# Perceiver layer on one core: bf16 halves in the expert product, 64-wide scan tiles with the first half finished early, and a reordered start

## The diff under test

In the expert stage the hidden values and W2 are split into a bf16 high and low part (ScalarE makes the high part of the hidden values, GpSimd the low part and both parts of W2), and the down product becomes three bf16 products. Each half's down product is placed in the middle of the next half's up products. In the state-space stage the decay, gain and mix tiles keep only the 64 columns of a token's own batch, the D * xs term becomes a product with a diagonal matrix that opens the PSUM group, and the first four tiles are gated, projected and normalised while the last four are scanned. The square sum of y is summed over both channel halves on TensorE instead of GpSimd. ScalarE's root table is loaded ahead, and one vT copy stands between the gelus. At the start two query products go ahead of the maxima, the value products of batch 2 are made before the loop, and keys are made ahead of the second maxima of a step.

```diff
--- before.py
+++ after.py
+SPARE_FIRST += [("q", 1, 0), ("q", 1, 1)]
+SPARE_LATER = [("q", 1, 2), ("q", 1, 3)] + [("v", 1, 0), ("v", 1, 1), ("q", 2, 0), ("q", 2, 1), ("v", 1, 2),
                ("v", 1, 3), ("q", 2, 2), ("q", 2, 3)] + [("k", 2, c) for c in range(4)]
...
-    order += [("m", 0, u) for u in range(16)] + [("t", 0, 0)]
+    order += [("m", 0, u) for u in range(16)] + [("t", 0, 0), ("v", 2, 0), ("v", 2, 1)]
     for i in range(B):
         for k in range(NK):
-            order += [("m",) + unit for unit in units_at(i, k)]
-            if k in V_STEPS and i + 2 < B:
+            order += [("m",) + unit for unit in units_at(i, k)[:1]]
+            if k in V_STEPS and 0 < i < B - 2:
                 order += [("v", i + 2, V_STEPS.index(k))]
+            order += [("k",) + half for half in keys_at(i, k)]
+            order += [("m",) + unit for unit in units_at(i, k)[1:]]
             if k == turn_step(i) and i + 1 < B:
                 order += [("t", i + 1, 0)]
-            order += [("k",) + half for half in keys_at(i, k)]
             order += [what for what in tail_at(i, k) if what[0] != "w" and what[2] == 0]
     return order
...
-                if u < 12:
+                if u < 10:
                     make_spare(SPARE_LATER[u])
+                elif u >= 12:
+                    make_spare(SPARE_LATER[u - 2])
             pe.wait_ge(s_nident, 16)
             turn_max(0)
-            for what in SPARE_LATER[12:]:
-                make_spare(what)
+            for half in range(2):
+                vals(2, half)
...
+            def skipped(h2):
+
+                if h2:
+                    pe.wait_ge(s["bcc"], 4)
+                else:
+                    pe.wait_ge(s["conv"], 6)
+                pe.wait_ge(s["silu"], 4 * h2 + 2)
+                for b in range(2):
+                    for c in range(2):
+                        pe.matmul(y_out(h2, b, c), keep.skip[:, c, :],
+                                  xbc[:, c, half(h2)].rearrange("p (t b q) -> p t b q", b=2, q=LQ)[:, :, b, :],
+                                  start=(c == 0), stop=False, skip_group_check=True)
+
+            def state(t):
+                pe.wait_ge(s["mix"], t + 1)
+                pe.wait_ge(s["dtx"], t + 1)
+                for h in range(MH):
+                    r = 64 * (h % 2)
+                    for b in range(2):
+                        rows = slice(LQ * b, LQ * b + LQ)
+                        last = pe.matmul(y_out(t // 4, b, h // 2)[r:r + 64, t % 4, :],
+                                         dtx[rows, t, 64 * h:64 * h + 64], mix[rows, t, h, :],
+                                         start=False, stop=True, skip_group_check=True)
+                if t % 4 == 3:
+                    last.then_inc(s["ya"], 1)
+
+            def project_out(h):
+                pe.wait_ge(s["mix"], 4 * h + 4)
+                pe.wait_ge(s["yc"], 2 * h + 2)
+                for t in range(4 * h, 4 * h + 4):
+                    for c in range(2):
+                        pe.matmul(ps[:, CB_SLOT, tok(t)], y[:, c, tok(t)], wout_n[:, c, :],
+                                  start=(c == 0), stop=(c == 1))
+                pe.wait_ge(s["ysq"], 2 * h + 2)
+                for t in range(4 * h, 4 * h + 4):
+                    for c in range(2):
+                        last = pe.matmul(bank(RMS_BANK[h])[:, t:t + 1], y_sq[:, c, tok(t)], ones[:],
+                                         start=(c == 0), stop=(c == 1))
+                last.then_inc(s["out"], 1)
 
             pe.wait_ge(s["zsil"], 1)
             overlap(0)
@@ -1208,37 +1269,28 @@
...
             turn_x(1)
+            pe.wait_ge(s["ones"], 1)
+            skipped(0)
             spread(2)
+            turn_x(2)
+            turn_x(3)
             overlap(1)
+            state(0)
+            state(1)
...
+            state(2)
+            state(3)
+            turn_x(4)
+            turn_x(5)
+            skipped(1)
+            state(4)
+            state(5)
+            turn_x(6)
+            turn_x(7)
+            project_out(0)
+            for t in range(6, NT):
+                state(t)
+            project_out(1)
 
...
+            def scan(c):
+                dve.wait_ge(s["bcc"], c + 1)
                 dve.tensor_tensor_scan(gain[:, c % 2, :], decay_all[:, c % 2, :],
                                        delta[:].rearrange("p c q -> p (c q)"), 0.0,
                                        ALU.mult, ALU.add).then_inc(s["scan"], 1)
+
+            def mixed(c):
+
                 if c % 2 == 0:
...
-                    dve.tensor_tensor(mix[:, t, :, :], gain[:, c % 2, half(t % 2)].rearrange(
-                        "p (h q) -> p h q", h=MH), ps[:, CB_SLOT, tok(t)].unsqueeze(1).to_broadcast([P, MH, P]),
-                        ALU.mult).then_inc(s["mix"], 1)
+                    dve.tensor_tensor(mix[:, t, :, :], gain[:, c % 2, 256 * (t % 2):256 * (t % 2) + 256].rearrange(
+                        "p (h q) -> p h q", h=MH), cb_out(t).unsqueeze(1).to_broadcast(
+                        [P, MH, LQ]), ALU.mult).then_inc(s["mix"], 1)
                 for t in (2 * c, 2 * c + 1):
                     dve.wait_ge(s["xt"], t + 1)
                     dve.tensor_tensor(dtx[:, t, :].rearrange("p (h c) -> p h c", h=MH),
                                       pt[:, t % 2, 0:2 * P].rearrange("p (h c) -> p h c", h=MH),
                                       dt[:, t, :].unsqueeze(2).to_broadcast([P, MH, 64]),
                                       ALU.mult).then_inc(s["dtx"], 1)
-            dve.wait_ge(s["zsil"], 4)
-            for h in range(2):
+
+            def gated(h):
+                dve.wait_ge(s["zsil"], 2 * h + 2)
                 dve.wait_ge(s["ya"], h + 1)
                 for c in range(2):
-                    count(dve.scalar_tensor_tensor(out=y[:, c, half(h)], in0=xbc[:, c, half(h)],
-                                                   scalar=vecs[:, V_D + c:V_D + c + 1],
-                                                   in1=ps[:, YA_SLOT[h], half(c)], op0=ALU.mult, op1=ALU.add))
-                    settle()
-                    dve.tensor_tensor(y[:, c, half(h)], y[:, c, half(h)], zg[:, c, half(h)],
-                                      ALU.mult).then_inc(s["yc"], 1)
-
-            dve.wait_ge(s["u"], NT)
-            for h in range(2):
+                    def by_batch(buf):
+                        return buf[:, c, half(h)].rearrange("p (t b q) -> p b t q", b=2, q=LQ)
+
+                    got = ps[:, YA_SLOT[h], :].rearrange("p (b c t q) -> p c b t q", b=2, c=2, q=LQ)[:, c]
+                    dve.tensor_tensor(by_batch(y), got, by_batch(zg), ALU.mult).then_inc(s["yc"], 1)
+
+            def rms_request(h):
                 tiles = slice(4 * h, 4 * h + 4)
                 dve.wait_ge(s["out"], h + 1)
-                dve.tensor_scalar(rms[:, tiles], bank(6 + h)[:, tiles], 1.0 / 256, EPS,
+                dve.tensor_scalar(rms[:, tiles], bank(RMS_BANK[h])[:, tiles], 1.0 / 256, EPS,
                                   ALU.mult, ALU.add).then_inc(s["r"], 1)
                 dve.wait_ge(s["r"], 2 * h + 1)
                 dve.reciprocal(rms[:, tiles], rms[:, tiles]).then_inc(s["r"], 1)
-                if h:
-                    norm_apply(y1, 0, 3, rstd)
+
+            def joined(h):
+
                 dve.wait_ge(s["rq"], h + 1)
                 for t in range(4 * h, 4 * h + 4):
                     dve.scalar_tensor_tensor(out=y1[:, t, :], in0=ps[:, CB_SLOT, tok(t)], scalar=rms[:, t:t + 1],
                                              in1=u[:, t, :], op0=ALU.mult, op1=ALU.add).then_inc(s["y1"], 1)
                 dve.wait_ge(s["y1"], 4 * h + 4)
-                norm_request(y1, h)
+
+            scan(0)
+            mixed(0)
+            scan(1)
+            mixed(1)
+            scan(2)
+            gated(0)
+            mixed(2)
+            scan(3)
+            mixed(3)
+            rms_request(0)
+            gated(1)
+            dve.wait_ge(s["u"], NT)
+            joined(0)
+            norm_request(y1, 0)
+            rms_request(1)
+            norm_apply(y1, 0, 3, rstd)
+            joined(1)
+            norm_request(y1, 1)
             norm_apply(y1, 1, 4, rstd)
...
-            def finish(e, h, part):
+            def finish(e, h, par, part):
 
                 if part == 0:
-                    pe.wait_ge(s["hid"], e * 6 + (3 * h + 3 + 2))
-
+                    pe.wait_ge(s["lo"], e * 6 + (3 * h + 3 + 3))
                     pe.wait_ge(s["acc"], e * 2 + (h + 1))
+                    if h == 0:
+                        pe.wait_ge(s["w2s"], e * 2 + 2)
+                w_hi2, w_lo2 = of_expert(w2_hi, e), of_expert(w2_lo, e)
                 for t in (2 * part, 2 * part + 1):
+                    o = down[:, h, P * t:P * t + P]
                     for n in range(NH):
-                        last = pe.matmul(down[:, h, P * t:P * t + P], hid[:, h, n, P * t:P * t + P],
```

(172 more changed lines are left out.)

84 lines of the change are left out of this document (30 added, 54 removed).

## What the kernel has to compute

```python
x = x + xattn(layernorm(x), ctx)     # x (16, 64, 128), ctx (16, 1601, 128), 16 heads of 8
x = x + block(layernorm(x))          # mamba2, then an MLP with gelu, each with a residual
x = x + moe(layernorm(x))            # 8 experts, top 2 by distance

# mamba2: d_inner 256, state 64, 4 heads of 64
xBC = silu(causal_conv4(xBC));  dt = softplus(dt_raw + dt_bias)
h = exp(dt * A) * h + (dt * xs) outer B;  y = h . C + D * xs      # scan over 64 tokens
y = y * silu(z);  y = y * rsqrt(mean(y * y) + eps) * norm_w;  out = y @ out_proj
# moe, for every expert e, H = 342
h = silu(x @ Wg[e] + bg[e]) * (x @ W1[e] + b1[e])
out += we[:, e] * (h @ W2[e] + b2[e])
```

## The kernel as it stood

| what | value |
|---|---|
| median of 3 runs | 608.58 us (608.32 to 609.47) |
| the profiled execution | 609.61 us, span 607.8 us |
| PE / DVE / ACT / POOL busy | 88% / 70% / 59% / 42% |
| PE busy in 440 to 460 us | 14.74 us of 20, granted clock 0.66 |
| PE busy in 460 to 480 us | 16.57 us of 20, granted clock 0.91 |
| PE busy in 500 to 540 us | 39.73 us of 40, granted clock 1.00 |
| PE busy in 540 to 580 us | 40.00 us of 40, granted clock 1.00 |

### Its profile

One profiled execution on the slowest core, in us unless ns is written; L12 is line 12 of the kernel. 1 busy time (PEld: TensorE's weight loads), 2 busy tenths in 40 slices (PEclk: granted clock), 3 DMA queues, 4 the chain that ended last, 5 costly groups with the idle time before them and its releaser, 6 DMA issues. The chain is left out here.

```text
span 607.8 us, 17717 instructions
## 1 busy us (share of the span) xinstructions
PE 533.9 (88%) x7478; PEld 353.5 (58%) x7478; DVE 424.9 (70%) x754; ACT 358.3 (59%) x655; POOL 257.7 (42%) x137
## 2 busy tenths in 40 slices
PE   2795899999998899999999889977676979999997
PEld 1532655665565565566556556644465647777786
DVE  5174877888787788888878778347898565455454
ACT  4773476777677678777767759854813533233231
POOL 2694966658567467655854497022002000000000
PEclk9785899999999999999999889988758979999999
DMA  7794936965784684595557381011000000000001
GB/s 212 114 153 73 187 46 96 141 81 92 108 109 76 96 116 78 88 139 76 92 60 108 82 133 39 2 44 53 1 1 0 1 1 1 1 1 0 0 0 35
DMA packets 16405, 41.57 MB, mean 68 GB/s; under 512 B 3990, under 2 KB 6814, under 8 KB 16218
## 3 DMA queue, kind: packets, MB, share of 16 engines
q1 hardware_dynamic: 15592, 40.09, 40.2%
q10 hardware_dynamic: 740, 0.42, 0.2%
HBM read 19.70 MB, written 0.52 MB: 33 GB/s over the span
## 5 line engine op out<-in xcount | busy, mean ns | idle before, releaser
L880 DVE TENSOR_REDUCE half_max<-wide 128x2 f32<-128x802 f32 x256 | 241.7, 989 | 60.1 <-PE wide L570 56.4
L806 ACT ACTIVATE probs<-score 128x512 f32<-128x512 f32 (+1 forms) x416 | 225.8, 596 | 67.0 <-PE score L621 66.6
L641 PE MATMUL sums<-probs,values 128*32 128x192 f32 (+3 forms) x3328 | 133.4, 279 | 3.9 <-issue 3.9
L641 PEld LDWEIGHTS sums<-probs,values 128*32 128x32 f32 (+1 forms) x3328 | 87.2, 109 | 57.8 <-issue 27.3
L570 PE MATMUL wide<-k_stack,q_cur 48*128 48x401 bf16 x512 | 89.0, 346 | 8.8 <-issue 4.2
L621 PE MATMUL score<-q_cur,k_stack 50*128 50x128 bf16 (+1 forms) x1664 | 84.3, 221 | 12.0 <-ACT probs L806 5.0
L621 PEld LDWEIGHTS score<-q_cur,k_stack 50*128 50x128 bf16 (+1 forms) x1664 | 51.5, 96 | 43.5 <-issue 14.5
L1753 ACT ACTIVATE gate<-gu,gate_bias 114x512 f32<-114x512 f32 x48 | 32.9, 687 | 68.3 <-PE gu L1719 65.1
L405 POOL TENSOR_TENSOR ctx_hi<-ctx_in,one 128x1601 bf16<-128x1601 f32 x15 | 42.9, 2859 | 70.5 <-PE wide L492 61.7
L1838 DVE SCALAR_TENSOR_TENSOR hid_e<-gu,keep_bgu,gate 114x512 f32<-114x512 f32 x48 | 36.0, 751 | 51.9 <-ACT gate L1753 51.9
L417 POOL TENSOR_TENSOR k_hi<-k_full,one 128x1601 bf16<-128x1601 f32 x15 | 42.9, 2857 | 52.9 <-ACT k_full L788 38.6
(11 more groups left out here) (290 smaller groups left out, 725.4 us busy)
## 6 DMA issues: line engine op xcount, KB each, us to landing
k_stack<-k_hi SPq DMA_DIRECT2D x64, 204.0 KB, 6.4
ctx_in<-in_ctx SPq DMA_DIRECT2D x56, 200.1 KB, 6.2
k_stack<-k_lo SPq DMA_DIRECT2D x32, 204.0 KB, 8.6
ctx_in<-in_wgu SPq DMA_DIRECT2D x16, 171.0 KB, 4.4
keep_w<-in_w SPq DMA_DIRECT2D x1, 1368.0 KB
ctx_in<-in_ctx SPq DMA_DIRECT2D x1, 800.5 KB, 8.4
keep_x<-in_x SPq DMA_DIRECT2D x1, 512.0 KB, 6.8
out<-keep_x SPq DMA_DIRECT2D x2, 256.0 KB, 2.3
```

The costliest lines, as they stand in the source:

```text
L641: last = pe.matmul(sums[32 * g:32 * g + 32, first * LQ:(first + heads) * LQ], values[0:m, n, k, VW * g + 2 * c:VW * g + 2 * c + 32], probs ...
L806: nc.scalar.activation(probs[0:m, step % NPROB, :].rearrange("r (g p c) -> r p g c", g=G, p=2)[:, p], score[0:m, (2 * step + p) % NSCORE, ...
L880: dve.tensor_reduce(half_max[:, b % 2, :, u // 4, u % 4], wide[:, w, :].rearrange("p (c k) -> p c k", c=2)[:, :, 0:CH], AX.X, ALU.max).the ...
```

## Forecast, written ahead of the run

Each changed stage had its own bound: TensorE in the expert stage, VectorE in the state-space stage, with TensorE the bound for part of it. 608.6 - 15 - 8 - 1.5 = 584 us, range 577 to 592 us.

## On the chip

Run time went down by 2.6%.

The changed kernel took 593.2 us (591.34 to 596.57, median of 4 runs) against 609.03 us before; the ratio is 0.9736, with a 95% interval of 0.9679 to 0.9793. That is about 16 us faster, where 25 were forecast, and it lies 1.2 us above the top of the range. The profiled execution took 596.57 us, the slowest of its four, with a span of 594.7 us.

What follows compares the result with a forecast made beforehand.

Steps and rivals of the forecast that it cites:

- the down product's gain: Expert stage: 576 bf16 products at 32.3 us replace f32 records at 47.9 us, 15.6 us less; 15 us counted.
- 0.6 was allowed: Expert stage: 0.6 us taken off the gain for a longer chain before the last down product.
- The forecast's rival: Expert loop: GpSimd slow beside VectorE, 138 us for the stage against 109, time about 628 us; slower had chance 0.03.
- The state-space term: State-space stage: scans, mix and D term take 9.8 us off VectorE; 8 us kept, as TensorE becomes the bound for part.
- The MLP's term: MLP: gains nothing, because the second half's products still wait for its vT copy.
- The step that missed: Start: batch 2's values, 39 products, 2.2 us, move into the wait for the shift's transfer; 1.5 us counted.

Runs made afterwards that it cites:

- joined kernel: All three parts of the change (start, state-space stage, expert stage) made together against the kernel before: 593.2 us, ratio 0.9736.
- one more kernel: The changed kernel plus 26 filler bf16 products on TensorE in the state-space stage's wait for the second half's gate: 591.88 us, ratio 0.9703.
- the repeat: The changed kernel run once more with nothing altered, as control for two further kernels on the same chip: 592.97 us, ratio 0.9749.

## Looking back

### Why the prediction was wrong

**What the time is made of.** The change is worth 15.8 us between the medians, not the 25 that were forecast. In the profiled executions, whose spans differ by 13.1 us, the expert stage went from 118.0 to 112.4 us, 5.6 less where 15 were forecast; the scans and what follows them to the MLP lost 3.7 us where 8 were forecast; the start and the attention loop 4.3 where 1.5 were forecast. Each part alone gave its share: the new start 605.16 us against 609.98 (ratio 0.9947), the state-space stage alone 603.93 (0.9886), the expert stage alone 603.23 (0.9896). The product, 0.9731, is close to the joined kernel's 0.9736. The main cause of the measured gain is thus three gains side by side: 3.0 to 3.5 us from an earlier transfer, about 4 to 7 us from shorter VectorE work in the state-space stage, and 5.6 to 7.2 us from the bf16 down product. The main cause of the miss is the expert stage, 9.4 of the 25 us: the down product's gain was sized 5 us too large, and the stage's start and end took back 3 to 5 us.

**The down product was mis-sized: 15.6 us forecast, 10.6 there to be had.** The forecast subtracted 32.3 us for the bf16 products from 47.9 us for the 384 f32 records. For the f32 side it took busy time for the time that the work holds TensorE. Records overlap. Twelve of them are shown as 1.50 us, while the product behind them starts after 1.33 us, so a half's 24 records hold TensorE for 2.66 us and 16 halves for 42.6. The bf16 side, sized by the distance from start to start, was right: 18 products in 1.00 us, 2.0 us a half, 32 us in all. The difference is 10.6 us, and the loop shows it: from one half to the next 6.57 us became 5.90, eleven times alike. The Trainium skill (Perfetto Trace Analysis, "Identifying the Most-Contended Engine") says that the busy share of matmuls is not a good measure of how close a kernel is to its limit, because pipelined products look smaller in the trace. In this trace busy time misleads too, but the other way: 1.50 us are shown for 1.33 held. The Trainium skill (FP8 and Floating Point Precision, "TensorE Precision Notes") counts four passes for true f32. By that page alone three bf16 products would save a quarter, an estimate of 10.7 us on the 42.6; the trace agrees, with 0.222 us held by the two records of an f32 product against 0.167 for three bf16 products.

**The stage's start and end gave 3 to 5 us of that back, where 0.6 was allowed.** GpSimd's new split of W2 runs beside VectorE's first routing steps, and these swell: 0.69, 0.18, 0.23 and 0.20 us became 1.20, 0.90, 0.56 and 0.92. The first gates wait for these steps through ScalarE's root. The first three halves took 21.6 us before, 23.6 joined and 21.95 with the expert stage changed alone, where about 2 us less was due; the joined kernel's 1.7 us more than the latter are products at half the clock after a wait of 2.04 us. Making the split wait until the routing was done brought the four steps back to their old times and the stage from 112.5 to 109.6 us. That shows the split as the cause of the swelling and of about 1.1 us. The other 1.7 us are the clock, and why it fell is open: with the expert stage alone it stayed full after a wait of 1.89 us. The forecast's rival, GpSimd too slow beside VectorE, was to cost the stage 138 us against 109 now; the stage before took 118.0 us, so its 628 us should have read about 619, and neither came. It named the right pair of engines and the wrong place: it feared GpSimd slowed by VectorE inside the loop, where GpSimd kept 1.16 us an operation. It was VectorE that was slowed, at the stage's start, by operations on SBUF. The Trainium skill (GPSIMD Engine Reference, "Key points") says that GpSimd shares its SBUF interfaces with VectorE and contends with its two-input and two-port instructions; the trace agrees, as the steps that swelled have all their operands in SBUF, while a routing step that reads one from PSUM kept 0.19 us in the middle of a GpSimd operation, and a hidden value's step, likewise with one in PSUM, took 0.74 us. In the third half two more routing steps swell beside the low parts, from 0.16 and 0.22 us to 1.07 and 1.18, and TensorE waits 1.39 us for the next hidden value; no run took this one away. At the end the last down product now also waits for its own split, 1.05 us, and from the last half's first product to the end it is 14.2 us instead of 13.8.

**The state-space term was right in its mechanism and too large in every profiled execution: 8 us forecast, 3.7 to 7.0 found.** The forecast took 9.8 us off VectorE and kept 8 of them for TensorE's added work. VectorE's scans, mix and D term fell by 9.3 us. TensorE took part of it back, in two ways. Its order does: the D product stands ahead of the third spread, so VectorE waits 1.3 us for a transposed tile. Later VectorE waits 2.1 us for the first half's square sums, and the last two tiles' products stand behind these on TensorE. And its clock does: the first D product took 3.37 us at a granted clock of 0.54, where the second took 1.89 at 1.00, and in the profiled execution the second half's projection and square sums ran at 1.2 GHz, 3.18 and 3.41 us, where they take 2.02 and 1.84 at 2.4 GHz. The kernel run again had the full clock there and 25.2 us for the stretch instead of 27.1; in one more kernel, where the first D product took 2.85 us, it was 23.7, which is 7.0 less than the 30.8 before. So the size of this term varies with the clock, by 3 us from run to run, and the forecast of 8 lies above all that was profiled; by its time the part alone gave 7.0 us (4.3 to 9.6), so 8 is not ruled out for the median. What decides the clock there is open: the same 1.57 us of idle ended in half clock in the profiled execution and in the one with this part alone, and in full clock in the repeat and in the kernel with the late split of W2. The MLP's term, nothing, held within a microsecond (22.2 us before, 23.1 after; 22.3 to 23.7 in the other kernels).

**The start was sized too small: 1.5 us forecast, 3.0 to 3.5 found.** The step that missed took the gain for TensorE's value products moved into a wait of fixed length. TensorE was not what ended the wait. The transfer of the shift (made from the row maxima and needed by the scores) is issued by ScalarE, in its own order, and stood behind four evacuations of batch 2's keys, which waited for products; the new order makes these keys before the shift. It was issued 3.88 us after the shift's last step began, and now after 0.42 us. TensorE still waits for it, 0.17 to 1.97 us with the value products in front, where it waited 3.1 us before. The attention loop, which no longer makes these values, was 0.8 us shorter in this pair; loops of one and the same order differed by 2 us and more between kernels, so that part is not shown.

### What to carry to other kernels

Size a product by the distance between starts in a dense stretch, never by busy time over count, and do so on both sides of the comparison; here that alone was 5 us. When work is put on GpSimd, look which short VectorE steps of another chain run at the same time, above all those that a stage's first gate waits for, and start the new work after them. Do not count on a full clock for TensorE's products behind a wait of 1.5 to 2 us: here it came out either way. When a wait ends on a transfer, look at the queue that issues it and what stands ahead of the issue on that engine.

### What the runs showed of the hardware that was not expected

A VectorE step of 0.18 to 0.20 us on 32 or 64 elements took 0.90 to 0.92 us beside a GpSimd operation on SBUF. The delay is no fixed price: in the five traces of kernels with the new expert stage, each of the 20 short steps with all its tensors in SBUF that started during a GpSimd operation ended 0.02 to 0.09 us after that operation did; a step of 512 columns, 0.69 us by itself, ended 0.55 us after it. So such a short step costs what is left of the GpSimd operation, up to 1.2 us here. The step of the same line that reads its products from PSUM took 0.19 us between two that were hit.

The last step of the first shift started at 45.6 or at 48.9 us in executions of the same start code, and the first score product moved with it. A comparison of two single traces by absolute times can be 3 us off for that reason; the distance between two events in one chain stayed within 0.5 us for one start code.

The same program with the same wait of 1.57 us ran the 32 records behind it at a granted clock of 0.55 in one execution (6.5 us) and of 1.00 in another (3.8 us).
